# Adding the experts' returned rows on VectorE instead of GpSimd in the first round of a hybrid attention and mixture-of-experts kernel

**Profile.** How to read it: one execution, slowest core, us unless ns; L and a number is a source line. 1 busy time by engine, 2 the same in 40 slices (tenths; PEclk the granted TensorE clock), 3 DMA queues, 4 the chain that set the end, 5 groups by cost and what they waited for, 6 DMA issues and landing times. The chain is left out here.

```text
span 1038.9 us, 22644 instructions
## 1 busy us (share of the span) xinstructions
PE 782.9 (75%) x6381; PEld 585.1 (56%) x6382; DVE 590.1 (57%) x1574; ACT 518.9 (50%) x1304; POOL 578.9 (56%) x617
## 2 busy tenths in 40 slices
PE   0955852899998789899968899999659979883000
PEld 0534431799888656566645555665459969783000
DVE  6685695233345558689882877776463323444122
ACT  0334632677666456566535555664447737652000
POOL 5401777777477887789000007771037756775774
PEclk9965886899999989899985999999579989997555
DMA  9910111566565312110000001111015635555222
GB/s 263 378 45 6 51 54 51 155 189 187 154 180 158 109 39 52 52 32 0 0 1 1 2 2 47 51 52 50 1 60 180 186 122 172 166 166 156 73 71 76
DMA packets 77434, 98.40 MB, mean 95 GB/s; under 512 B 14104, under 2 KB 65200, under 8 KB 76080
## 3 DMA queue, kind: packets, MB, share of 16 engines
q1 hardware_dynamic: 57952, 60.84, 18.8%
q0 software_dynamic: 16384, 33.59, 11.0%
q10 hardware_dynamic: 3024, 3.09, 1.0%
HBM read 45.04 MB, written 52.43 MB: 94 GB/s over the span
## 5 line engine op out<-in xcount | busy, mean ns | idle before, releaser
L460 POOL DMA_INDIRECT tok_rows<-t_rows,slot x256 | 249.8, 976 | 322.3 <-DVE slot L1323 245.1
L471 POOL DMA_INDIRECT got<-exp_rows,slot x256 | 247.0, 965 | 106.2 <-issue 76.8
L633 PE MATMUL ps<-tT,w1s 128*128 128x256 f32 x640 | 172.2, 393 | 24.4 <-issue 21.1
L955 ACT ACTIVATE hT<-ps,w1s 128x256 f32<-128x256 f32 x320 | 134.1, 470 | 109.4 <-PE ps L633 108.4
L645 PEld LDWEIGHTS ps<-w2T,hT 128*128 128x128 f32 x1280 | 169.9, 194 | 9.8 <-issue 1.6
L645 PE MATMUL ps<-w2T,hT 128*128 x1280 | 171.0, 277 | 0.5
L1351 DVE TENSOR_TENSOR o_sb<-ps,b_all 128x256 f32<-128x256 f32 x160 | 67.9, 425 | 149.0 <-PE ps L645 141.5
L633 PEld LDWEIGHTS ps<-tT,w1s 128*128 128x128 f32 x640 | 112.7, 197 | 37.5 <-issue 23.1
L1428 DVE TENSOR_TENSOR t_rows<-ps,causal 128x1024 f32<-128x1024 f32 x96 | 114.5, 1220 | 24.0 <-PE ps L733 22.5
L733 PE MATMUL ps<-qx,qk 32*128 32x512 f32 x512 | 104.5, 662 | 11.3 <-DVE t_rows L1428 11.3
L1343 DVE COPY w1s<-w1T 128x258 f32 x160 | 54.2, 339 | 68.9 <-issue 63.4
(11 more groups left out here) (177 smaller groups left out, 1123.1 us busy)
## 6 DMA issues: line engine op xcount, KB each, us to landing
ts<-tok_rows SPq DMA_DIRECT2D x160, 128.0 KB
exp_rows<-o_sb SPq DMA_DIRECT2D x160, 128.0 KB
tok_rows<-got SPq DMA_DIRECT2D x10, 1024.0 KB, 11.5
tok_rows<-t_rows,slot POOLq DMA_INDIRECT x256, 2.2
got<-exp_rows,slot POOLq DMA_INDIRECT x256, 2.5
out_x<-x SPq DMA_DIRECT2D x8, 512.0 KB, 3.3
got<-in_L_ffn_w ACTq DMA_DIRECT2D x1, 1024.0 KB, 13.3
b_all<-in_L_ffn_b ACTq DMA_DIRECT2D x1, 512.0 KB, 5.6
```

The costliest lines, as they stand in the source:

```text
L460: pool.indirect_dma_start(tok_rows[h], bass.IndirectOffsetOnAxis(ap=slot[:, k, h, t:t + 1], axis=0), t_rows[:, h, t, :], None).then_inc(sc ...
L471: pool.indirect_dma_start(got[:, k, t, :], None, exp_rows[h], bass.IndirectOffsetOnAxis(ap=slot[:, k, h, t:t + 1], axis=0)).then_inc(gathe ...
L633: last = nc.tensor.matmul(ps[:, 2 + b, c * SLOTS:(c + 1) * SLOTS], w1s[:, j, c * P:(c + 1) * P], tT[:, b, :], start=True, stop=True)
L955: last = nc.scalar.activation(hT[:, b, c, :], ps[:, 2 + b, c * SLOTS:(c + 1) * SLOTS], ACT.Gelu, bias=w1s[:, j, HID + c:HID + c + 1])
```

**Old kernel.**

- median of 3 runs: 1035.52 us (1031.71 to 1039.59)
- profiled execution, its own time: 1040.62 us
- its span in the profile: 1038.9 us
- PE (TensorE matmul) busy: 782.9 us (75%)
- DVE (VectorE) busy: 590.1 us (57%)
- ACT (ScalarE) busy: 518.9 us (50%)
- POOL (GpSimd) busy: 578.9 us (56%)
- of that, indirect transfers L460 and L471: 249.8 + 247.0 us
- of that, weighing and adding L488, L491, L493: 24.9 + 16.4 + 15.5 us, x24, x12, x12
- mean granted TensorE clock: 0.865

**Computes.**

```python
def ffn(x, norm_weight, gate_w, w1, b1, w2, b2):
    t = x * rsqrt(mean(x * x, -1) + RMS_EPS) * norm_weight
    tokens = t.reshape(-1, D)
    gate_scores, expert_idx = top_k(tokens @ gate_w.T, 2)       # 2 of 8 experts
    routing_weights = softmax(gate_scores)
    combine = zeros((T, E)).at[arange(T)[:, None], expert_idx].add(routing_weights)
    # out = sum over experts e of combine[:, e] * (gelu(tokens @ w1[e].T + b1[e]) @ w2[e].T + b2[e])
    return x + out

x = x + attn_a(layernorm(x), ...)
x = x + ffn(layernorm(x), ...)        # first round of experts
x = x + attn_b(layernorm(x), ...)     # linear attention, den = q . cumsum(k)
x = x + ffn(layernorm(x), ...)        # second round of experts
```

**Patch.** GpSimd's `add_rows` and its semaphore `weighted` are taken out, so GpSimd goes from the gather of half 0 directly to that of half 1. VectorE's `combine`, which was there before for other chunks, is called for the last four chunks of half 0 behind steps 0 to 3 of layer B, and for the eight chunks of half 1 behind steps 8 to 15. It weighs and adds one expert's rows tile by tile in one operation, then the other's, and takes the same statistics as `added_stats` did. The steps of this half of layer B, before partly in hardware loops on VectorE, are written out one by one.

```diff
@@ GpSimd @@
-            def add_rows(call, q):
-                pool.wait_ge(combined, call * CHUNKS + q * PART_CHUNKS)
-                pool.wait_ge(residual_added, (call + 1) * HT)
-                for c in range(q * PART_CHUNKS, (q + 1) * PART_CHUNKS):
-                    n = call * CHUNKS + c + 1
-                    if c % BACK_CHUNKS == 0:
-                        pool.wait_ge(gathered[call][c // BACK_CHUNKS], 16 * 2 * QUAD * BACK_CHUNKS)
-                    rows = [got[:, k, c * QUAD:(c + 1) * QUAD, :] for k in range(2)]
-                    xs = x[:, (n - 1) * QUAD:n * QUAD, :]
-                    for k in range(2):
-                        p = prob[:, k, call, c * QUAD:(c + 1) * QUAD].rearrange("p (t a) -> p t a", a=1)
-                        last = nc.gpsimd.tensor_tensor(rows[k], rows[k], p.to_broadcast([P, QUAD, D]), ALU.mult)
-                    last.then_inc(weighted, 1)
-                    pool.wait_ge(weighted, n - PART_CHUNKS)
-                    nc.gpsimd.tensor_tensor(rows[0], rows[0], rows[1], ALU.add).then_inc(first_added, 1)
-                    pool.wait_ge(first_added, n)
-                    nc.gpsimd.tensor_tensor(xs, xs, rows[0], ALU.add).then_inc(combined, 1)
-
             for rnd in range(2):
                 for h in range(HALVES):
                     scatter(rnd * HALVES + h, h)
                 for h in range(HALVES):
                     gather(rnd * HALVES + h, h)
-                    if rnd == 0:
-                        for q in range(1 - h, PARTS):
-                            add_rows(h, q)
@@ VectorE, layer_b(h), h == 0 @@
-                    def added_stats(c):
-                        dve.wait_ge(combined, c + 1)
-                        for j in range(QUAD):
-                            tile_stats(c * QUAD + j)
-
-                    def step_and_second_part(n, b):
-                        step(n, b)
-                        added_stats(n + PART_CHUNKS)
-
-                    def step_and_second_half(n, b):
-                        step(n, b)
-                        added_stats(n - (B_STEPS - CHUNKS) + CHUNKS)
-                    straight(0, PART_CHUNKS, 2, step_and_second_part)
-                    settle()
-                    scale_b(PT, PT, 2)
-                    looped(dve, PART_CHUNKS, B_STEPS - CHUNKS, 2, step)
-                    looped(dve, B_STEPS - CHUNKS, B_STEPS - 2, 2, step_and_second_half)
-                    straight(B_STEPS - 2, B_STEPS, 2, step_and_second_half)
+                    for n in range(B_STEPS):
+                        step(n, n % 2)
+                        if n < PART_CHUNKS:
+                            combine(0, PART_CHUNKS + n)
+                        if n == PART_CHUNKS - 1:
+                            settle()
+                            scale_b(PT, PT, 2)
+                        if n >= B_STEPS - CHUNKS:
+                            combine(1, n - (B_STEPS - CHUNKS))
```

More of the change, by code:

```diff
@@ L254, in build_hybrid @@
         gathered = [[sem(f"gathered{h}_{g}") for g in range(CHUNKS // BACK_CHUNKS)] for h in range(HALVES)]
-        weighted = sem("weighted")
         first_added = sem("first_added")
```

**Estimate beforehand.** VectorE was taken to bound the first half of layer B, second round. 12 x 2.2 - 4 x 0.5 - 1.2 = +23 us for combines less relief, +9 us for TensorE's clock: 1035.5 + 23 + 9 = 1067 us, range 1055 to 1080.

**After the run.** The kernel now needs 2.6% more time.

The changed kernel takes 1060.77 us (median of 4 runs, 1058.01 to 1064.52), the kernel before 1033.62 us in the same comparison (median of 4, 1027.65 to 1039.59). The ratio is 1.0265, 95% interval 1.0195 to 1.0335: slower by 27 us. The forecast was 1067 us, range 1055 to 1080.

What follows compares the result with a forecast made beforehand.

Steps and rivals of the forecast that it cites:

- 2.2 us a step: Layer B, second round, first half: a combine behind each of twelve of sixteen steps adds about 2.2 us.
- VectorE sets the pace: First half of layer B, second round, some 150 us of the span: VectorE was taken to bound it.
- The wait inside the step: Layer B steps: the divide's 1.16 us wait for TensorE answers the masks, so work behind a step does not fill it.
- the rival by which nearly nothing is added: VectorE's added work overlaps TensorE waits, 1.16 + 0.18 us a step: 1037 us, or 1024; chance within 1% 0.04.
- six steps at 1.5 us: Layer B steps with a combine: TensorE's clock drops in about six of twelve, about 1.5 us each, +9 us.
- The relief from GpSimd: Layer B: VectorE's scans no longer stretched by GpSimd's adds, saving 0.5 us in four steps and about 1.2 us at the start.
- 1.2 us for the stretched operations there: Start of layer B: without GpSimd's adds beside them, VectorE's scans save about 1.2 us.

**Why the prediction was right.**

**The main cause is VectorE's own work in series.** A step of layer B takes two tiles, from VectorE's masks (its product of TensorE's scores with the causal mask) to the next masks. Each of the twelve chunks added 2.30 us of VectorE behind a step, where the masks had almost no waiting left. The steps at the full clock went from 9.2 to 11.3 us. With the changed program and nobody adding, the stretch of layer B took 155.7 us; with the combines, and TensorE kept busy so that its clock held, 181.9 us: 26.2 us for twelve combines, 2.2 us each. The prediction had said 2.2 us a step from the length of a combine, 2.3 us, less a gap of 0.18 us. That difference is 2.12 us, and plain steps show it, 2.1 us; the average reaches 2.2 us by the step with the scales (2.6 us longer) and the last one (3.5 us), with 0.8 us given back behind the scales.

**That VectorE sets the pace, as the prediction put it, holds only once its masks no longer wait for TensorE.** Steps of the kernel before that hold no statistics of another four tiles took 9.3 us as well. One of them (stretch, length, busy PE, PEld, DVE, ACT and POOL, clock, DMA, GB/s), and the masks of the next (start, us, operation, wait before):

```profile
429.60:438.90 9.30, 9.30 (x108) 5.85 (x109) 7.03 (x13) 6.06 (x16) 7.05 (x8) 1.00 0.19 49
```

```profile
438.95 2.36 DVE L1428 TENSOR_TENSOR t_rows<-ps,causal 128x1024 f32<-128x1024 f32 x2 [1.04 <-PE ps L733]
```

VectorE was busy for 7.03 us of 9.30, TensorE for all of it, and the masks waited 1.04 us for TensorE. The four tiles' statistics, 0.9 us, filled that wait in the other steps and cost nothing. What the combine met was the rest of it, 0.18 us.

**The wait inside the step did not absorb it.** The prediction argued that the 1.16 us for which the divide (VectorE's product with the reciprocal of the denominator, between two masks) waits for TensorE answer to the masks just made, so that work put behind a step pushes both back. In the changed kernel the divide still waits 1.21 us in a step of 11.28 us. Had the wait been slack, twelve steps would have been about 14 us cheaper, and the rival by which nearly nothing is added would have had a case.

**TensorE's clock added a second, smaller part, of about the size that was named.** Masks that come later leave TensorE idle for 1.70 us at the start of a step, and in five of the steps behind a combine the clock then fell: the granted clock read 0.87 in a step of 12.78 us and 1.00 in one of 11.28 us, and 32 products took 1.94 us in the slower one, at first, and 1.08 us later in it. The same 1.70 us stood at the start of the steps in which the clock did not fall, about every second one; what decides between them is not shown. Filling the idle time with products whose results nobody uses brought four of the five steps to 11.3 us and the one with the scales from 16.9 to 15.4 us, the stretch from 188.3 to 181.9 us and the time from 1060.8 to 1055.2 us. TensorE's steps were written out for it, which was not run alone. The prediction had taken six steps at 1.5 us, 9 us; measured were five steps at 1.5 us in the profile, a net 6.3 us in the stretch and 5.6 us in the median. The forecast, 1067 us, lay 6 us above the 1060.8 us measured: about 3 us of that are this term, and 2 us the kernel before, whose median was 1033.6 us and not 1035.5 us. The Trainium skill, "TensorE: Matmul & The Clock Gate", section "What's actually happening", says that the clock is at either half or full rate and nothing between; by that, 0.87 is a mean over a step part of which ran at 1.2 GHz and the rest at 2.4 GHz, and the 1.94 and 1.08 us for the same 32 products agree. The Trainium skill, "TensorE: Matmul & The Clock Gate", section "A second HAM failure mode: psum-queue depth-cycling", reports of another kernel that short idle times between groups of products, often enough, made the clock go back and forth; with idle times of 1.70 us in each step it did so here.

**The relief from GpSimd was real and small.** Nothing waited for GpSimd's adds, and its 57.8 us less of busy time came back as a longer idle time before the next scatter: 185.9 us instead of 129.3 us. What was gained was VectorE's operations beside it, in four steps of 9.7 to 9.9 us that would otherwise take 9.2 to 9.3. The twelve combines are 27 us of VectorE's work, but its busy time rose by 16.6 us only, so some 11 us of stretching went with GpSimd's adds. Little of that reached the kernel's time: with the steps written out and GpSimd adding it took 1030.9 us, with nobody adding 1025.9 us. VectorE in a step of the kernel before, beside GpSimd's adds (start, us, operation):

```profile
481.07 0.68 DVE L1411 SCALAR_TENSOR_TENSOR qk<-ps,hT 128x512 f32<-128x512 f32 x1
481.79 1.32 DVE L1418 TENSOR_TENSOR_SCAN zc<-one_row,qk 128x256 f32<-128x256 f32 x1
483.14 1.32 DVE L1423 TENSOR_TENSOR qz<-zc,qk 128x256 f32<-128x256 f32 x1
```

and the same operations with GpSimd quiet, in the changed kernel:

```profile
491.41 0.68 DVE L1386 SCALAR_TENSOR_TENSOR qk<-ps,hT 128x512 f32<-128x512 f32 x1
492.12 0.69 DVE L1393 TENSOR_TENSOR_SCAN zc<-one_row,qk 128x256 f32<-128x256 f32 x1
492.85 0.42 DVE L1398 TENSOR_TENSOR qz<-zc,qk 128x256 f32<-128x256 f32 x1
```

The two that read both inputs from SBUF stretch; the first, with one input in PSUM, does not. The Trainium skill, "SBUF — State Buffer", section "Who interferes with whom", says that a VectorE instruction with two SBUF inputs contends with a GpSimd instruction that reads SBUF, and one with at most one SBUF input, outside certain modes, does not; the trace agrees. A step shows only 0.5 to 0.6 us of this 1.5 us, since the divide's wait for TensorE, 1.16 us without contention, had gone to nothing: a delay behind the masks can use that wait, a delay ahead of them cannot.

**The sum, and why the two profiles differ by less than the medians.** The stretch got +26.2 us from the combines and +6.3 us from the clock, and with nobody adding it was 2.7 us shorter than before; together that is the measured +29.9 us. The 2.7 us are not all relief from GpSimd: with the steps written out and GpSimd still adding, the stretch was already at 156.1 us, against 158.4 us before and 155.7 us with nobody adding. The medians differ by 27.1 us, the profiled spans by 17.4 us: the profiled execution of the kernel before took 1040.6 us, 7.0 us above its median, that of the changed kernel 1058.0 us, 2.8 us below its own. The difference lies in stages whose instructions the change did not touch. All that follows the stretch took 505.3 us in the profile before, 494.3 us in the changed kernel's and 496.7 to 498.0 us in the four others. The stage between the two halves of layer B, in windows of the kernel before and of the changed kernel:

```profile
533.58:568.39 34.81, 24.92 (x140) 16.01 (x140) 14.29 (x58) 18.59 (x50) 0.00 (x0) 0.53 0.01 1
```

```profile
562.02:591.39 29.37, 18.92 (x140) 11.89 (x140) 14.30 (x59) 18.14 (x50) 0.00 (x0) 0.74 0.00 1
```

At a clock of 0.53 this stage took 34.8 us, at 0.74 it took 29.4 us. It took 29.5 us with the steps alone written out, with nobody adding and with four chunks on VectorE, and 32.2 us, at a clock of 0.61, with TensorE filled, so its length goes with the clock that it meets and not with who adds the rows. Who compares this change by two profiles alone would put it 10 us too low.

**What stays open.** The start of layer B is earlier by 1.4 us in the changed kernel's profile; over the six profiles it is at 371.1 to 374.7 us where GpSimd leaves the first four chunks alone and at 375.2 and 378.1 us where it adds them. The prediction took 1.2 us for the stretched operations there, and they are seen: the first scan and the product behind it took 1.24 and 1.08 us before, 0.69 and 0.42 us in the changed kernel. But the starts of single profiles scatter by more than that, so how much of it reached the kernel's time was not settled. Nor is it known why the clock fell in about every second of the lengthened steps and not in each.

**What to carry to other kernels.**

Before work is moved off an engine that nobody waits for, read what the receiving engine's loop is bound by: work put behind a step is free only as far as the operation right behind it was waiting. Here the masks had waited 1.0 us for TensorE; statistics of 0.9 us had filled that, and a combine of 2.3 us then cost 2.1 us, although VectorE shows 1.2 us of idle time in the same step, since that idle time is TensorE's answer to what VectorE has just done. Add what the longer step does to TensorE: here it was idle for 1.7 us a step and ran part of five steps at its lower clock, a fifth of the measured cost. Contention with GpSimd costs less than the stretching of the single operations where a wait behind them takes it up; here a step gave back 0.5 us of 1.5 us.

**What the hardware showed beyond that.**

One copy of expert weights on VectorE, from one SBUF tensor into another, started beside GpSimd's first adds in the kernel before and took 2.05 us, where the one ahead of it took 0.30 us; the prediction had not looked there.

```profile
352.88 0.30 DVE L1343 COPY w1s<-w1T 128x258 f32 x1 [0.34 <-issue]
...
354.84 2.05 DVE L1343 COPY w1s<-w1T 128x258 f32 x1 [0.33 <-issue]
...
357.15 1.08 DVE L1343 COPY w1s<-w1T 128x258 f32 x1
```

GpSimd's two weighings, which start at 354.69 us, take 2.04 us together, about as long as the stretched copy. With the steps written out and GpSimd adding, one copy took 0.80 us; in the four kernels in which GpSimd adds nothing at this point, none of these copies from 335 us on took over 0.35 us. So a copy with a single SBUF input can be stretched too. And adding work to TensorE can shorten a kernel: with 70 products more, whose results nobody uses, and TensorE's steps written out for them, it was 5.6 us faster, and the clock read 1.00 in the steps where it had read 0.87.
